# Turning probabilities and half of the normalised tiles outside TensorE, with weights loaded in small parts

## The edit

P: VectorE transposes each unit's P in 32x32 blocks (`e.transpose`), SyncE writes two units' P to DRAM, and four loads bring it back in turned order. `values` follows `scores` by five units in place of three, and the PSUM bank set free becomes a fourth bank for projections. Norms: ScalarE applies the scaling that VectorE applied. Of the 50 norm turns 25 (ln1 from tile 8 on, all of ln3) are done by a VectorE block transpose and 16 SBUF to SBUF transfers each; of the other eight ln1 tiles VectorE copies one half back from PSUM. The ln2 store goes tile by tile with two buffers. The weight slabs come in 24 parts over a pair, Wo in 32, and the first W1 load waits until the third quarter of x tile 0 is there.

```diff
     def settle():
-        xn_sent[L][b] = ("pe_turned", ("xn", use, t))
+        by_pe = use == "ln2" or use == "ln1" and t < FIRST        # FIRST = 8
+        xn_sent[L][b] = ("pe_turned", ("xn", use, t)) if by_pe else ("dve_t", (use, t))
...
         if u >= LAG:                                              # LAG = 5, was 3
             late.append(lambda: go(("values", u - LAG, *at_u[u - LAG])))
         late.append(lambda: go(("scores", u, pr, t)))
-        if u >= 2:
-            late.append(lambda: go(("turn", u - 2, *at_u[u - 2])))
         events.setdefault(k + 3, []).append(lambda: go(("norm", u, pr, t)))
+        if u % 2:
+            events.setdefault(k + 3, []).append(lambda: go(("swap", u // 2)))
...
+    def parts(pr, m):                                             # m: slot 0 to 40 of a pair
+        if pr < PAIRS - 1:
+            first = 8 if pr == 0 else 0
+            for i in range(24):
+                if m == first + i * (40 - first) // 24:
+                    go(("slab_part", pr + 1, "kqv"[i // 8], i % 8, last_piece[0]))
...
     # sync
+            elif kind == "ln_swap":
+                sp.wait_ge(S("dve_t"), (use, t))
+                for q in range(4):
+                    for a in range(4):
+                        src = view(Tb[L][n % 2], 32 * q, (128, 16), (1, 32), p0=32 * a, p=32)
+                        dst = view(xnt(L, g), i * 128 + 32 * a, (w, 16), (1, 32),
+                                   p0=32 * q, p=32)
+                        e.dma_start(dst, src).then_inc(*S(f"xn_turned_{L}{n % 2}").mark(n, 16))
+            elif kind == "store_xn2":                             # by tile, was by group
+                e.dma_start(..., view(xn2s[t % 2], 0, (128, 16), (1, 128)))
+            elif kind == "swap":
+                sp.wait_ge(S("dve_pb"), 2 * v + 1)
+                e.dma_start(pd[row:row + 128, :], Pb[v % 2][:, :])
+                sp.wait_ge(S(f"p_kept{v % 2}"), v)
+                for q in range(4):
+                    e.dma_start(view(PTs[v % 2], 0, (384, 4), (1, 384), p0=32 * q, p=32),
+                                bass.AP(pd, row * 1536 + q * 384,
+                                        [[1536, 32], [32 * 1536, 4], [1, 384]]))
     # gpsimd
+                gp.wait_ge(S("x_first2"), 0)
                 e.dma_start(*rows(0)).then_inc(*S("w1_loaded_a0").mark(0, 16))
     # tensor
-            elif kind == "turn":
-                for h in range(2):
-                    for j in range(j0, 3):
-                        ins = e.transpose(pPT[:, o:o + 128], Pn[b][:, o:o + 128], idb[:, :])
     # vector
-                for h in range(2):
-                    e.tensor_scalar(xnb[L][b][:, h * 1024:(h + 1) * 1024], ...)
+            elif kind == "ln_swap":
+                e.transpose(Tb[L][n % 2][:, :], xnb[L][b][:, :])
-            elif kind == "turn":
-                e.tensor_copy(out, src)                           # pPT to PTs
+                e.transpose(view(Pb[v % 2], (u % 2) * 192, (384, 4), (32, 6), (1, 32)),
+                            view(Pn[b], 0, (32, 4), (128, 6), (1, 32)))
     # scalar, in ln_out
+                e.activation(xnb[L][b][:, :], xbuf(L, t)[:, :], AF.Identity,
+                             bias=sdb[k][:, 3:4], scale=sdb[k][:, 2:3])
```

More of the change, by code:

```diff
@@ L21 @@
 EPS = 1e-5
+FIRST = 8
 QSCALE = float(128 ** -0.5)
@@ L94, in schedule @@
     xn_sent = {"a": {}, "c": {}}
+    xn_bufs = {"a": 1, "c": 1}
     xn_in = {}
+    swaps = {"a": 0, "c": 0}
+    swap_of = {}
+    marks["swap_of"] = swap_of
+    marks["turned_by"] = {}
     xn_late = deque()
@@ L107, in norm, with turn, swap @@
         xn[L] = n + 1
-        b = n % 2
-        go(("ln", L, t, use, b))
-        xn_late.append((L, t, use, b))
+        go(("ln", L, t, use, n % 2))
+        xn_late.append((L, t, use, n % 2, n % xn_bufs[L]))
     def settle():
-        L, t, use, b = xn_late.popleft()
-        go(("ln_out", L, t, use, b, xn_sent[L].get(b)))
-        xn_sent[L][b] = ("pe_turned", ("xn", use, t))
+        L, t, use, k, b = xn_late.popleft()
+        go(("ln_out", L, t, use, k, b, xn_sent[L].get(b)))
+        by_pe = use == "ln2" or use == "ln1" and t < FIRST
+        xn_sent[L][b] = ("pe_turned", ("xn", use, t)) if by_pe else ("dve_t", (use, t))
         xn_in[(use, t)] = b
-    def turn(L, t, use, g, i):
+    def turn(t, use, g, i):
         for half in range(2):
-            go(("ln_turn", L, xn_in[(use, t)], half, g, i, t, use, tb["n"]))
+            n = tb["n"]
+            marks["turned_by"][n] = "dve_turned" if half and use == "ln1" else "act_turned"
+            go(("ln_turn", xn_in[(use, t)], half, g, i, t, use, n))
             tb["n"] += 1
-        if use == "ln2" and g < NG - 1 and i == GROUPS[g][1] - 1:
-            go(("store_xn2", g))
+        if use == "ln2" and g < NG - 1:
+            go(("store_xn2", t))
+    def swap(L, t, use):
+        n = swaps[L]
+        swaps[L] += 1
+        swap_of[(use, t)] = n
+        a = [(g, t - a) for g, (a, k) in enumerate(GROUPS if L == "a" else CGROUPS)
+             if a <= t < a + k][0]
+        go(("ln_swap", L, t, use, xn_in[(use, t)], n, *a))
     def w1_begin(L, g, e):
@@ L200, in schedule @@
     go(("weights_a",))
[L201 to L204, removed]
+    norm("a", 0, "ln1")
+    settle()
+    norm("a", 1, "ln1")
+    turn(0, "ln1", 0, 0)
+    settle()
+    norm("a", 2, "ln1")
+    turn(1, "ln1", 0, 1)
+    settle()
+    turn(2, "ln1", 0, 2)
     begun = [w1_begin("a", 0, e) for e in range(4)]
@@ L212, in schedule @@
             settle()
-            turn("a", 3, "ln1", 1, 0)
-    turn("a", 4, "ln1", 1, 1)
+            turn(3, "ln1", 1, 0)
+    turn(4, "ln1", 1, 1)
     for e in range(4):
@@ L231, in first_filler @@
     def first_filler():
-        turn("a", 5, "ln1", 2, 0)
+        turn(5, "ln1", 2, 0)
         w1("a", 1, 15)
@@ L238, in first_after @@
             settle()
-            turn("a", 6, "ln1", 2, 1)
+            turn(6, "ln1", 2, 1)
         elif t == 1:
@@ L246, in schedule @@
     softmax("a", 1)
-    vu("a", 1, lambda: (turn("a", 7, "ln1", 2, 2), w1("a", 2, 0)))
+    vu("a", 1, lambda: (turn(7, "ln1", 2, 2), w1("a", 2, 0)))
     for g in range(2, NG):
@@ L256, in both @@
             at(e + 1, settle)
-            at(e + 2, turn, L, t, use, gt, i)
+            if use == "ln1":
+                at(e + 2, swap, L, t, use)
+            else:
+                at(e + 2, turn, t, use, gt, i)
         if g == 2:
@@ L330, in schedule @@
     ready_after = [(0, 2), (2, 4), (4, 7), (7, 10), (10, 13), (13, 16)]
+    last_piece = ["slab_first"]
+    def parts(pr, m):
[4 more added lines that the diff above has]
+                    go(("slab_part", pr + 1, "kqv"[i // 8], i % 8, last_piece[0]))
+        else:
+            for cg, first in ((0, 1), (3, 12), (1, 21), (2, 29)):
+                if first <= m < first + 8:
+                    go(("wo_part", cg, m - first, last_piece[0]))
+            if m == 37:
+                go(("load_o", 0))
+            elif m == 38:
+                load_x1(0)
+            elif m == 39:
+                load_x1(1)
+            elif m == 40:
+                load_x1(2)
+                go(("load_o", 1))
     for pr in range(PAIRS):
+        m = 0
         for g in range(NG):
@@ L337, in schedule @@
                 go(("proj", kind, pr, g, k, i, before))
[L338 to L346, removed]
-                        settle()
[L348 to L353, removed]
+                if pr == 0 and m < 7:
+                    t = GROUPS[NG - 1][0] + m // 2
+                    if m % 2 == 0 and m < 6:
+                        norm("a", t, "ln2")
+                    elif m % 2:
+                        settle()
+                    if m and m % 2 == 0:
+                        turn(t - 1, "ln2", NG - 1, m // 2 - 1)
+                    if m == 6:
+                        marks["turns"] = tb["n"]
+                parts(pr, m)
+                last_piece[0] = (kind, pr, g, k)
+                m += 1
                 between()
@@ L356, in schedule @@
                 at_last = start_unit(slot[0] + 2 * i, pr, t)
-            if pr == PAIRS - 1 and g == 1:
-                for cg in (1, 2, 3):
-                    go(("load_wo", cg))
     end_units(at_last)
[L361 to L364, removed]
+    for t in range(3, 7):
         load_x1(t)
@@ L381, in settled, with swap3 @@
         settle()
-    def turn3(t):
-        turn("c", t, "ln3", *place(t))
+    def swap3(t):
+        swap("c", t, "ln3")
     for t in range(ROWS_LAST):
@@ L510, in emit @@
     xnTa = [at(f"xnTa{s}", 152 * K + 12 * K * s, 16 * 384, BF16) for s in range(2)]
-    xna = [at(f"xna{s}", 184 * K + 4 * K * s, D, BF16) for s in range(2)]
-    xn2s = at("xn2s", 192 * K, 16 * 384, BF16)
+    xna = [at("xna0", 184 * K, D, BF16)]
+    Ta = [at(f"Ta{s}", 188 * K + 12 * K * s, D, BF16) for s in range(2)]
+    xn2s = [at(f"xn2s{s}", 192 * K + 4 * K * s, D, BF16) for s in range(2)]
```

(117 more changed lines are left out.)

136 lines of the change are left out of this document (61 added, 75 removed).

## The computation

```python
def ffn(x):                      # U (8,2048,64), V (8,64,2048), W1 (2048,2048), W2 (2048,8)
    h = relu(x @ W1 + b1)
    alpha = softmax(h @ W2 + b2)             # 8 weights for each row
    vx = einsum('krd,bsd->bskr', V, x)
    uvx = einsum('kdr,bskr->bskd', U, vx)
    return einsum('bsk,bskd->bsd', alpha, uvx)

def attn(x):                     # 16 heads of 128, blocks of 64 rows
    q, k, v = heads(x @ Wq), heads(x @ Wk), heads(x @ Wv)
    scores = q @ k.T / sqrt(128)             # only where |block(i) - block(j)| <= 2
    return merge(softmax(scores) @ v) @ Wo

x = x + 0.5 * ffn(layernorm(x))
x = x + attn(layernorm(x))
x = x + 0.5 * ffn(layernorm(x))
```

## Where the time went without the edit

| what | value |
|---|---|
| time, median of 3 (lowest to highest) | 1868.71 us (1868.34 to 1868.86) |
| the profiled execution's own time | 1870.22 us |
| span of the profiled core; of the 8 cores | 1868.7 us; 1861.8 to 1868.7 us |
| mean granted TensorE clock of the core | 0.994 |
| busy: PE matmul, DVE, ACT, POOL | 1810.1, 777.2, 540.0, 75.4 us |
| PE share of the chain of waits | 94% |
| attention, 450 to 1280 us: PE busy | 827.2 of 830 us |
| 130 to 450 us: PE busy | 300.5 of 320 us |
| first transpose on PE; first matmul with W1 | at 14.7 us; at 29.9 us |
| PE waiting for a normalised tile (xna), whole kernel | 32.8 us in 13 waits |

### Its profile

How to read it: one execution, slowest core, us unless ns; L and a number is a source line. 1 busy time by engine, 2 the same in 40 slices (tenths; PEclk the granted TensorE clock), 3 DMA queues, 4 the chain that set the end, 5 groups by cost and what they waited for, 6 DMA issues and landing times.

```text
span 1868.7 us, 34917 instructions; the slowest of 8 cores (1861.8 to 1868.7 us)
## 1 busy us (share of the span) xinstructions
PE 1810.1 (97%) x13620; PEld 1197.3 (64%) x13620; DVE 777.2 (42%) x1768; ACT 540.0 (29%) x1252; POOL 75.4 (4%) x92
## 2 busy tenths in 40 slices
PE   4998899999999999999999999999999999999998
PEld 3755455655777777777777777776444455565576
DVE  4055455543354444535444544444222333343331
ACT  3223333432433333333333333332000021331231
POOL 1000000000000000000000000000100000000000
PEclk9999899999999999999999999999999999999999
DMA  9953341249506060604124060396794493033111
GB/s 200 174 136 123 103 147 68 80 123 246 72 13 80 13 80 8 82 11 59 31 32 57 13 80 13 64 180 229 187 268 145 59 167 114 23 136 113 46 45 70
DMA packets 129056, 181.63 MB, mean 97 GB/s; under 512 B 3712, under 2 KB 114368, under 8 KB 118272
## 3 DMA queue, kind: packets, MB, share of 16 engines
q0 software_dynamic: 87424, 109.09, 32.3%
q1 hardware_dynamic: 41040, 70.26, 10.8%
q10 hardware_dynamic: 432, 0.05, 0.0%
HBM read 178.37 MB, written 59.77 MB: 127 GB/s over the span
## 4 chain that ended last, share of the span: by engine, by line
PE 94%; DVE 2%; DMA 2%; ACT 1%; issue 1%; SPq 0%; DVEq 0%; ACTq 0%
PE R L923 24%; PE R L847 19%; PE R L918 12%; PE R L990 12%; PE p L847 5%; PE R L898 5%; PE R L879 5%; PE p L830 2%; PE R L960 2%; PE p L976 2%; PE p L944 2%; PE p L898 1%; PE p L879 1%; DVE lnb L1018 1%; DMA xn2d<-xn2s 1%
## 5 line engine op out<-in xcount | busy, mean ns | idle before, releaser
L923 PE MATMUL R<-xn2T,wkS 128*128 128x384 bf16 (+1 forms) x1536 | 251.5, 317 | 0.9 <-DVE Xa L1084 0.9
L918 PE MATMUL R<-wvS,xn2T 128*128 128x256 bf16 x2176 | 250.6, 273 | 0.0
L923 PE MATMUL R<-xn2T,wqS 128*128 128x384 bf16 (+1 forms) x1536 | 238.0, 308 | 0.0
L918 PEld LDWEIGHTS R<-wvS,xn2T 128*128 128x128 bf16 x2176 | 211.6, 98 | 27.3
L990 PE MATMUL R<-Wo,Ob 128*128 128x512 bf16 x1024 | 222.8, 379 | 0.0
L847 PE MATMUL R<-xnTa,W1a 128*128 128x384 bf16 (+1 forms) x1216 | 199.2, 320 | 1.3 <-ACT xnTa L1179 1.3
L1135 DVE CAST ost<-p 128x256 bf16<-128x256 f32 x128 | 54.4, 425 | 349.3 <-PE p L944 349.3
L923 PEld LDWEIGHTS R<-xn2T,wkS 128*128 128x128 bf16 x1536 | 148.2, 98 | 77.6 <-issue 1.4
L923 PEld LDWEIGHTS R<-xn2T,wqS 128*128 128x128 bf16 x1536 | 148.3, 98 | 68.5
L847 PE MATMUL R<-xnTc,W1c 128*128 128x384 bf16 (+1 forms) x1216 | 185.4, 309 | 0.0
L990 PEld LDWEIGHTS R<-Wo,Ob 128*128 128x128 bf16 x1024 | 99.8, 98 | 118.3
(11 more groups left out here) (104 smaller groups left out, 1795.1 us busy)
## 6 DMA issues: line engine op xcount, KB each, us to landing
x1d<-Xa SPq DMA_DIRECT2D x16, 1024.0 KB, 3.9
Xc<-x1d POOLq DMA_DIRECT2D x16, 1024.0 KB, 10.9
y<-Xc SPq DMA_DIRECT2D x15, 1024.0 KB, 4.8
Xa<-x POOLq DMA_DIRECT2D x14, 1024.0 KB, 7.4
x2d<-Xc SPq DMA_DIRECT2D x10, 1024.0 KB, 5.6
Xc<-x2d POOLq DMA_DIRECT2D x10, 1024.0 KB, 10.0
wkS<-wk POOLq DMA_DIRECT2D x8, 1024.0 KB, 12.6
wqS<-wq POOLq DMA_DIRECT2D x8, 1024.0 KB, 19.4
```

The costliest lines, as they stand in the source:

```text
L918: ins = e.matmul(bank(i)[:, 0:256], xn2T[g][:, c * sw + k * 128: c * sw + (k + 1) * 128], ws[:, c * 256:(c + 1) * 256], start=(c == 0), st ...
L923: ins = e.matmul(bank(i)[:, 0:w], ws[:, c * 256 + k * 128: c * 256 + (k + 1) * 128], xn2T[g][:, c * sw: c * sw + w], start=(c == 0), stop= ...
```

## Expected

TensorE was taken to bound the kernel, at 94% of the chain of waits. Savings of 43, 22, 10 and 3 us sum to 78 us, giving 1791 us; 5 us given back for new waits makes 1796 us, range 1781 to 1832.

## On the chip

Run time went up by 7.3%.

The changed kernel took 2007.12 us (median of 4 runs, 2000.1 to 2010.06), the kernel before 1868.78 us beside it. The ratio is 1.0729 (95% interval 1.0705 to 1.0752). Predicted were 1796 us.

The account below looks back on a forecast made before the run.

Parts of the forecast that it names:

- by that a tile takes an estimated 6 us ... some 20 us remain after the last one: Norm tiles turned by transfers: at 12 ns a piece three take 18 us, fitting the 20 us left; a group lasts 68 us.
- Not by much where loads compete: Turned tiles and P coming back through queues: both fit in time, but narrowly beside loads; 5 us given back for new waits.
- The rival that the prediction named: Transferred norm tiles: 79 ns a piece, 40 us a tile, some seven groups stall 50 us each; 2140 us; chance of slower 0.12.
- hardly quicker: Start of the kernel: x tiles no longer share queues with W1, while scaling on ScalarE gains hardly any speed; 3 us saved.
- its 50 us of busy time: Work added off TensorE: ScalarE gains some 50 us, with VectorE staying under 60% busy.
- A turn of P: Attention: each turn taken off TensorE saves 0.34 us, over 128 units 43 us.
- The store of the second norm by tile: Stage a: two buffers by tile remove TensorE's 8.2 us wait and a little low clock behind it; 10 us saved.
- store and start: Two terms: 10 us from the ln2 store in stage a, 3 us from x tiles not sharing queues with W1.
- The 22 us for 25 norm turns: Norm turns taken off TensorE: 0.89 us each, for 25 tiles 22 us saved.

## Afterwards

### Why the prediction was wrong

**Main cause.** The kernel became slower because tiles turned by transfers reach TensorE late. With those 25 turns put back on TensorE the kernel took 1933 to 1942 us, some 70 us less than the changed kernel's 2007, and the 72 us that TensorE (PE in the profile) had waited for transferred tiles were gone. With the scaling already back on VectorE, putting the turns back gave about 103 us, from 1983 to 1880. Two smaller causes are the scaling on ScalarE and a load of weights that passed a load of Ob, the output of attention that the product with Wo reads. With all three undone the kernel took 1855 to 1856 us, against 1869 before.

**The step that failed** is the prediction's "by that a tile takes an estimated 6 us ... some 20 us remain after the last one". It held that the 16 transfers of a turned tile would end before TensorE needed the tile. It priced the tile by the DMA engines' time for its 8192 pieces, which was even too high (12 ns a piece; 9.3 measured), and it gave one thing no price and another too small a one:
- The issue. A tile is 16 transfers, and each held the SyncE queue 0.63 us, 10.8 us a tile with the gaps, while the engines were 41% busy. Three tiles took 34.7 us, not 18. The slack was wrong too: in the first such group VectorE had the third tile ready 7 us before TensorE wanted it, not 20, and the queue was still busy with the second. TensorE waited 12 us, with a granted clock of 0.80 in the 10 us after it.
- The meeting with large loads. "Not by much where loads compete" was worth 5 us in the sum. Behind the product with Wo, where 2 MB weight tiles were loaded, one issue stood 18.7 us and TensorE waited 37.4. With those loads held back until the tiles had landed the 37 us went, and a new issue of 18.3 us stood in the next group where the loads had moved.

The rival that the prediction named (small pieces at 79 ns each, 2140 us) had the right operation and the wrong price: the pieces were cheap. The Trainium skill, on the page "DMA: Bandwidth & Descriptors", in the section on bandwidth, says that transfers under 64 KB are descriptor-dominated and should be batched to 1 MiB; its figures there are for loads from HBM issued by GpSimd. This trace bears out the direction for transfers of 32 KB between SBUF tiles, which took 0.63 us to issue and 2.0 us to land, each; but the time went into the issues, not into the pieces. The page "VectorE: DVE Perf Modes" of the Trainium skill, under "Rules for kernel authors", sends a 128 by 128 transpose to TensorE where PSUM will do as the destination; the run with the 25 turns back there agrees, by 70 us.

**Scaling on ScalarE** was said to be "hardly quicker", and its 50 us of busy time stood in the prediction as work off TensorE, at no price. It was slower on the path. One instruction of 2.09 us replaced two of 0.81 of which the first released TensorE, and relus waited behind it: TensorE waited 50 us for scaled tiles and 36 us for relus, 33 and 8 before. With the scaling back on VectorE alone the relu waits fell to 10 us and the kernel gained 24. With the turns on TensorE as well, it gained about 55 (1935 to 1880), of which up to 18 may be a lower granted clock in the slower kernel's product with Wo (0.85 on the profiled core, 1.00 and 18 us less on another); stage a alone became 34 us shorter. The relu waits had also fallen to 4 us with the turns alone put back, so the scaling by itself does not make them. "ACT 29% busy" does not say that ScalarE has time at the moment when PE needs it.

**A load out of order** was not seen at all. At the end of attention the last product with P now falls one slot earlier in the list of steps, and that put stage c's first W1 loads ahead of a load of Ob on GpSimd's queue, and TensorE waited 28.5 us for Ob. With nothing but the order put back that wait was gone (one of 5.6 us stayed, ahead of the first matmul with Wo), and the one run that can be compared took 1977.5 us, 30 less; with turns and scaling back as well the order gave about 24 (1880 to 1856).

**What was right.**
- A turn of P costs TensorE what the distance between starts says, 0.34 us, and not the 0.50 of the row's length. Attention, less TensorE's waits in it, went from 819 to 781 us, 38 us; 43 had been forecast. 11 us went to new waits there, so 27 us remained.
- The store of the second norm by tile: ScalarE's wait for its buffer is gone, and with it TensorE's wait of 8.2 us. With turns and scaling undone stage a ended at 443.9 us in place of 455.8 on the profiled cores, and at 441.6 (core 1) in place of 450.5 (core 0 before), so 9 to 12 us earlier; 10 and 3 were forecast for store and start. The first W1 matmul came 3.1 us earlier in the changed kernel, at 26.8 us.

The 22 us for 25 norm turns were never collected: TensorE was freed of them and stood waiting for their replacement.

**What stays open.** With all three undone the kernel gains 0.8% (ratio 0.9922, 13 us), although attention alone gives 29 us and stage a 13. The product with Wo still takes 18 us more than before and starts 11 us late, with waits for Ob. The first load of Ob was issued 35 us before the last projection ended in the kernel before (1241.8 and 1277.3 us), 10 us before in the changed one (1290.2 and 1299.8) and 8 us before with all three undone (1227.1 and 1235.4), where it follows the last of the 32 parts of Wo on GpSimd's queue. That fits the late start, but no run moved this load; nor was it tried whether Wo in parts or the last P transfers do the rest. The second buffer of the scaled tile came back together with the turns and was not tried alone. Nor was it tried to share the 16 transfers of a tile between two queues. That the traffic of GpSimd's large loads holds up the issue of SyncE's transfers is shown; by which part of the DMA hardware, no run tells.

### What to carry to other kernels

Price a transfer three times: bytes and pieces on the engines, number of issues on the queue that sends them, and what else is in flight at that moment; here a tile was 6 us by the first at most, 10.8 by the second, and up to 60 with the third. Before work is moved off the busiest engine, look at what that engine waits for next: a unit that is off the path by busy time comes onto it when its result is due within one of its own instructions. When a pipeline's lag is changed, compare the order of loads on each queue before and after, since a load that moves by one slot can pass another.

### What the hardware showed unexpectedly

- A transfer of 32 partitions by 16 pieces of 64 bytes between SBUF tiles: 0.59 to 0.63 us of issue on the SyncE queue when nothing disturbs it, 2.0 us to landing, 9.3 ns of an engine for a packet. In the kernel before, a store of 1.5 MB in 768-byte pieces was one issue of 0.52 to 0.54 us.
- While GpSimd's casting loads kept the DMA share at about 1.3, the same issue stood up to 18.7 us (18.3 in another kernel, at a share of about 1.2), and a transfer took up to 30.1 us to land.
- VectorE's block transpose took 2.31 us for 128x2048 and 0.98 us for 128x768 bfloat16, against 0.55 us for the copy from PSUM that it replaced. In attention TensorE's only waits for P are 6.4 us in 2, for the transfers behind the transpose.
- P as blocks through DRAM, a write of 384 KB (3.4 us to landing) and four reads of 96 KB (3.3 us) for two units, kept up in nearly all of the 64 pairs: PE waited for it 4 times, 12.9 us.
